# q and k in one interleaved stack buffer, four transfers for a tile, GpSimd additions in halves, and new engine orders in an adaLN transformer block

## The diff under test

`qs` and `ks` become one buffer `kq`, in which k and q of a head stand side by side; the two `qk` buffers become one, with the parts in the order k low, q high, k high, q low. So the pair (q high, k high) and the pair (k low, q high) are each 512 neighbouring elements, and one transfer moves a pair to both stacks. The rows of a head are now: k high with q high (two transfers, row 0), q low with k high (row 1), and k low with q high (row 2). The high and low outputs of the second stage go to halves of `kq`. `add_bias` and `residual` on GpSimd add 256 columns at a time instead of 512, and `add_bias` no longer waits between its additions to `xs`. The order of `work_schedule` and of the instructions of SyncE, GpSimd, ScalarE, VectorE and TensorE is changed in many places; the kinds and the number of products stay.

```diff
-        qs = sb("qs", [P, H // 2, S], F32R)
-        ks = sb("ks", [P, H // 2, S], F32R)
+        kq = sb("kq", [P, H // 2, 2, S], F32R)
+        ks, qs = kq[:, :, 0, :], kq[:, :, 1, :]
...
-        qk = [sb(f"qk{p}", [P, 2, 2 * S], F32R) for p in range(2)]
+        qk = sb("qk", [P, 2, 4 * S], F32R)
+        K_LOW, HIGH, K_HIGH, Q_LOW = 0, S, 2 * S, 3 * S
...
-            st = qs if b % 2 == 0 else ks
-            return [st[:, p * EC:(p + 1) * EC, :] for p in range(2)]
+            half_ = kq[:, b % 2 * EC:(b % 2 + 1) * EC, :, :].rearrange("p h j q -> p (h j) q")
+            return [half_[:, p * EC:(p + 1) * EC, :] for p in range(2)]
...
-                for dst, at, parts in ((qs, 0, (0, 1, 0)), (ks, S, (0, 0, 1))):
-                    for r, p in enumerate(parts):
-                        row = ROWS * hp + DH * r
-                        sp.dma_start(dst[row:row + DH, i0:i0 + HT, :].bitcast(F32),
-                                     qk[p][:, slot, at:at + S].bitcast(F32)).then_inc(stack_in[t], 16)
+                row = ROWS * hp
+                heads = slice(i0, i0 + HT)
+                for dst, at in ((ks, K_HIGH), (qs, HIGH)):
+                    sp.dma_start(dst[row:row + DH, heads, :].bitcast(F32),
+                                 qk[:, slot, at:at + S].bitcast(F32)).then_inc(stack_in[t], 16)
+                for r, at in ((1, K_HIGH), (2, K_LOW)):
+                    sp.dma_start(kq[row + DH * r:row + DH * (r + 1), heads, :, :].bitcast(F32),
+                                 qk[:, slot, at:at + 2 * S].bitcast(F32)).then_inc(stack_in[t], 16)
...
-                link(pool.tensor_tensor(gbias[:, :], gate_k(k)[:, :], bias[:, :], ALU.mult))
+                for c in range(2):
+                    at = slice(c * D // 2, (c + 1) * D // 2)
+                    link(pool.tensor_tensor(gbias[:, at], gate_k(k)[:, at], bias[:, at], ALU.mult))
                 for t in range(QT):
-                    xt = xs[:, QT * b + t, :]
-                    ins = pool.tensor_tensor(xt, xt, gbias[:, :], ALU.add)
-                    if t < QT - 1:
-                        link(ins)
+                    for c in range(2):
+                        at = slice(c * D // 2, (c + 1) * D // 2)
+                        xt = xs[:, QT * b + t, at]
+                        ins = pool.tensor_tensor(xt, xt, gbias[:, at], ALU.add)
...
-                pool.tensor_tensor(xt, xt, tmp, ALU.add).then_inc(x_mid, 1)
+                for c in range(2):
+                    at = slice(c * D // 2, (c + 1) * D // 2)
+                    ins = pool.tensor_tensor(xt[:, at], xt[:, at], tmp[:, at], ALU.add)
+                ins.then_inc(x_mid, 1)
...
                 o = TILE_ORDER.index(t)
                 prev = TILE_ORDER[(o + 2) % 4]
                 if o >= 2 or b:
-                    act.wait_ge(stack_in[prev], 96 * (b + (o >= 2)))
+                    act.wait_ge(stack_in[prev], 64 * (b + (o >= 2)))
...
+            transpose_xn(1, 0)
             v_tile(0, 1)
             max_transpose(0, 0)
-            transpose_xn(1, 0)
             transpose_xn(1, 1)
             gate_products(1)
+            qk_tile(1, 0, 0, 1)
             both_scores(0, 0)
-            qk_tile(1, 0, 0, 1)
+            qk_tile(1, 0, 1, 2)
             both_scores(0, 1)
-            qk_tile(1, 0, 1, 2)
             pv(0, 0)
+            mod_parts(2, modB_in[0], gate_stage[1])
             both_scores(0, 2)
-            mod_parts(2, modB_in[0], gate_stage[1])
+            mod_parts(3, modB_in[1], gate_stage[0])
+            qk_tile(1, 2, 0, 1)
+            both_scores(0, 3)
+            qk_tile(1, 2, 1, 2)
+            max_transpose(0, 1)
             pv(0, 1)
```

More of the change, by code:

```diff
@@ L246, in hparts @@
         def hparts(n):
-            bufs = hT if n < B or n % 2 == 0 else [qk[0][:, :, :].rearrange("p a n -> p (a n)"),
-                                                   qk[1][:, :, :].rearrange("p a n -> p (a n)")]
-            return [t[:, :].rearrange("p (c q) -> p c q", c=KC) for t in bufs]
+            bufs = [t[:, :] for t in hT] if n < B or n % 2 == 0 else [qk[:, 0, :], qk[:, 1, :]]
+            return [t.rearrange("p (c q) -> p c q", c=KC) for t in bufs]
         def gate_k(k):
@@ L383, in ffn_weight @@
                 sp.dma_start(wst[:, i % RING, :], src).then_inc(wffn_in[i % RING], 16)
-            load_gate(0)
             stack(0, 0)
             stack(0, 2)
-            stack(0, 3)
+            load_gate(0)
             load_proj()
             load_gate(1)
+            save_gates(0)
+            stack(0, 3)
+            load_mod(3)
+            shift(0, 0)
+            load_mod(2)
             stack(0, 1)
[L392 to L395, removed]
             load_x(2)
@@ L398, in _ @@
             stack(1, 0)
+            shift(0, 1)
             load_x(3)
-            shift(0, 1)
             stack(1, 2)
             stack(1, 3)
+            save_gates(1)
             stack(1, 1)
@@ L406, in _ @@
             stack(2, 0)
+            shift(1, 1)
             stack(2, 2)
-            shift(1, 1)
             stack(2, 3)
@@ L411, in _ @@
             shift(2, 0)
+            spread_gate(2)
             stack(3, 0)
@@ L414, in _ @@
             stack(3, 2)
-            save_gates(1)
-            spread_gate(2)
             stack(3, 3)
+            shift(3, 0)
             spread_gate(3)
-            stack(3, 1)
-            shift(3, 0)
             ffn_weight(0)
             ffn_weight(1)
+            stack(3, 1)
             ffn_weight(2)
@@ L430, in _ @@
             ffn_weight(8)
+            ffn_weight(9)
+            ffn_weight(10)
+            ffn_weight(11)
             read_out(sp, "V", B - 1, QT - 1)
@@ L542, in _ @@
             mask_probs(0, 5)
+            mask_probs(0, 6)
+            add_bias(0, bias_p)
+            mask_probs(0, 7)
             rsqrt_var()
-            mask_probs(0, 6)
-            mask_probs(0, 7)
             mask_probs(1, 0)
             mask_probs(1, 1)
-            add_bias(0, bias_p)
             mask_probs(1, 2)
+            add_bias(1, bias_p)
             mask_probs(1, 3)
             residual(0, 0)
-            add_bias(1, bias_p)
+            mask_probs(1, 4)
             residual(0, 1)
-            mask_probs(1, 4)
             mask_probs(1, 5)
@@ L557, in _ @@
             mask_probs(1, 7)
+            rsqrt_var()
             mask_probs(2, 0)
-            rsqrt_var()
[L560 to L565, removed]
+            mask_probs(2, 1)
+            mask_probs(2, 2)
+            residual(1, 0)
+            mask_probs(2, 3)
+            residual(1, 1)
+            mask_probs(2, 4)
+            rsqrt_var()
             mask_probs(2, 5)
             mask_probs(2, 6)
-            rsqrt_var()
+            add_bias(2, bias_p)
             mask_probs(2, 7)
-            add_bias(2, bias_p)
             mask_probs(3, 0)
             mask_probs(3, 1)
-            add_bias(3, bias_p)
+            residual(2, 0)
             mask_probs(3, 2)
             mask_probs(3, 3)
-            residual(2, 0)
             residual(2, 1)
@@ L581, in _ @@
             mask_probs(3, 6)
+            add_bias(3, bias_p)
             mask_probs(3, 7)
             outer_product(0)
-            add_bias(4, bias_b)
             outer_product(1)
@@ L587, in _ @@
             residual(3, 1)
+            add_bias(4, bias_b)
             rsqrt_var()
@@ L632, in qk_high @@
                 if o >= 2 or b:
-                    act.wait_ge(stack_in[prev], 96 * (b + (o >= 2)))
+                    act.wait_ge(stack_in[prev], 64 * (b + (o >= 2)))
                 w = filled(act, "QK", b, t)
                 for j in range(2):
-                    ins = act.activation(qk[0][:, o % 2, j * S:(j + 1) * S], w[:, j * S:(j + 1) * S],
+                    ins = act.activation(qk[:, o % 2, HIGH + j * S:HIGH + (j + 1) * S], w[:, j * S:(j + 1) * S],
                                          ACT.Identity, bias=bias_qk[:, NT * j + t:NT * j + t + 1])
@@ L710, in _ @@
             weights(N_V, N_PROJ)
-            max_rows(0, 0)
             affine(1, 0)
             weights(N_PROJ, N_EARLY)
+            max_rows(0, 0)
             affine(1, 1)
             exps(0, 0)
+            qk_high(1, 0)
             exps(0, 1)
-            qk_high(1, 0)
             pv_out(0, 0)
+            mod_out(2)
             exps(0, 2)
-            mod_out(2)
+            qk_high(1, 2)
+            max_rows(0, 1)
             pv_out(0, 1)
             exps(0, 3)
-            qk_high(1, 2)
-            max_rows(0, 1)
             pv_out(0, 2)
             qk_high(1, 3)
+            pv_out(0, 3)
             exps(0, 4)
-            pv_out(0, 3)
+            exps(0, 5)
             pv_out(0, 4)
-            exps(0, 5)
-            affine(2, 0)
             exps(0, 6)
             qk_high(1, 1)
+            affine(2, 0)
             pv_out(0, 5)
-            pv_out(0, 6)
             max_rows(1, 0)
             exps(0, 7)
+            pv_out(0, 6)
+            pv_out(0, 7)
             affine(2, 1)
```

(246 more changed lines are left out.)

66 lines of the change are left out of this document (24 added, 42 removed), and 41 rows, old and new, of the table order.

## What the kernel has to compute

```python
mod = (silu(c) @ wmod).reshape(4, 6, 1, 512)          # sa, ca, ga, sb, cb, gb; |ga|, |gb| at least 0.25
h = layernorm(x) * (1 + ca) + sa                      # x: 4 x 256 x 512, f32
q, k, v = split(h @ w_attn + b_attn)                  # 32 heads of 16
s = q @ k.T / 16 + slope * (pos_k - pos_q), causal
x = x + ga * (softmax(s) @ v @ w_proj + b_proj)
h = layernorm(x) * (1 + cb) + sb
base = h @ base_w.T + base_b
hidden = h @ A.T                                      # 64 wide
w = top-2 of softmax(h @ router_w.T), 16 experts, renormalised
x = x + gb * (base + 0.5 * sum_e w_e * hidden @ B_e.T)
```

## Baseline

| | before |
|---|---|
| three runs | 341.19, 345.37, 350.82 us (median 345.37) |
| the profiled execution | 341.19 us, span 339.5 us |
| TensorE busy (matmul) | 310.9 us, 92%, 2383 instructions |
| VectorE busy | 231.7 us, 68% |
| ScalarE busy | 126.9 us, 37% |
| GpSimd busy | 116.2 us, 34%, 131 instructions |
| granted TensorE clock, mean | 0.967 |
| transfers | 34.45 MB, mean 101 GB/s |
| chain that ended last | PE 65%, DVE 12%, DMA 10%, SyncE's queue 6% |

### Its profile

One profiled execution on the slowest core, in us unless ns is written; L12 is line 12 of the kernel. 1 busy time (PEld: TensorE's weight loads), 2 busy tenths in 40 slices (PEclk: granted clock), 3 DMA queues, 4 the chain that ended last, 5 costly groups with the idle time before them and its releaser, 6 DMA issues.

```text
span 339.5 us, 6399 instructions
## 1 busy us (share of the span) xinstructions
PE 310.9 (92%) x2383; PEld 237.6 (70%) x2384; DVE 231.7 (68%) x631; ACT 126.9 (37%) x207; POOL 116.2 (34%) x131
## 2 busy tenths in 40 slices
PE   8999897798899999999999996999998999999995
PEld 3478653467687776877777874866776888788883
DVE  1567389666585784776882778698669888858532
ACT  7463005153363353453454432475643302220200
POOL 6303000122131177340304507553537053824700
PEclk9989699989999999999999999699999999999998
DMA  6998999719757177085245594302400000030201
GB/s 236 383 357 113 116 220 183 250 59 167 124 95 98 32 95 97 21 118 57 50 47 74 90 141 50 123 33 79 135 10 32 33 0 32 33 93 1 95 31 62
DMA packets 24750, 34.45 MB, mean 101 GB/s; under 512 B 3464, under 2 KB 16392, under 8 KB 24464
## 3 DMA queue, kind: packets, MB, share of 16 engines
q1 hardware_dynamic: 24720, 34.05, 48.6%
HBM read 19.08 MB, written 2.11 MB: 62 GB/s over the span
## 4 chain that ended last, share of the span: by engine, by line
PE 65%; DVE 12%; DMA 10%; SPq 6%; issue 4%; ACT 2%; DVEq 0%; ACTq 0%
PE work L1292 7%; PE score L1292 6%; PE score L1294 6%; PE score L1293 6%; PE work L1294 6%; PE work L1293 6%; PE work L1431 6%; PE score L1360 6%; DMA xs<-in_x 4%; SPq L336 3%; DMA qs<-mT 3%; DVE smax L938 3%; DMA ks<-qk 3%; PE work L1451 2%; DVE score L942 2%
## 5 line engine op out<-in xcount | busy, mean ns | idle before, releaser
L519 POOL TENSOR_SCALAR_AFFINE_SELECT arena<-arena 128x512 f32<-128x512 f32 x64 | 39.9, 647 | 119.5 <-ACT arena L673 119.5
L673 ACT ACTIVATE arena<-score 128x1536 f32<-128x1536 f32 x32 | 46.5, 1454 | 40.2 <-PE score L1379 38.4
L938 DVE TENSOR_REDUCE smax<-score 128x4 f32<-128x1024 f32 x32 | 39.0, 1220 | 14.1 <-PE score L1367 14.1
L1360 PE MATMUL score<-ks,qs 52*128 52x256 f32 x128 | 35.8, 354 | 5.5 <-DMA qs<-mT 3.8
L1292 PE MATMUL work<-hT,W 128*128 128x256 f32 x128 | 38.9, 304 | 0.8 <-DVE W L897 0.8
L1293 PE MATMUL work<-hT,W 128*128 128x256 f32 x128 | 36.7, 286 | 0.0
L1294 PE MATMUL work<-hT,W 128*128 128x256 f32 x128 | 36.6, 286 | 0.0
L1373 PE MATMUL score<-qs,ks 64*128 64x256 f32 x128 | 35.1, 349 | 0.0
L1360 PEld LDWEIGHTS score<-ks,qs 52*128 52x128 f32 x128 | 24.6, 192 | 12.6 <-issue 10.7
L942 DVE CUSTOM_DVE_ANT_0 score<-score,mask 128x128 f32<-128x128 f32 x128 | 33.0, 319 | 0.0
L1367 PE MATMUL score<-ks,qs 52*128 52x128 f32 x128 | 28.8, 225 | 0.0
(11 more groups left out here) (165 smaller groups left out, 768.9 us busy)
## 6 DMA issues: line engine op xcount, KB each, us to landing
qs<-qk SPq DMA_DIRECT2D x48, 128.0 KB, 4.3
ks<-qk SPq DMA_DIRECT2D x48, 128.0 KB, 5.4
arena<-in_w_mod SPq DMA_DIRECT2D x4, 1024.0 KB, 6.9
xs<-in_x SPq DMA_DIRECT2D x4, 512.0 KB, 8.3
arena<-in_w_qk SPq DMA_DIRECT2D x4, 512.0 KB, 9.9
xs<-in_w_mod SPq DMA_DIRECT2D x2, 1024.0 KB, 9.7
gate<-gate_rows SPq DMA_DIRECT2D x8, 256.0 KB, 4.1
arena<-in_w_b SPq DMA_DIRECT2D x8, 256.0 KB, 2.8
```

Of the source, the lines that this page charges most:

```text
L519: ins = pool.affine_select(out=part, in_=part, compare_op=ALU.is_ge, fill=0.0, base=0, pattern=[[0, GH], [1, P]], channel_multiplier=-1)
L673: act.activation(probs[:, g % 2, :], score[:, 1, :], ACT.Exp, scale=SCORE_SCALE).then_inc(exp_done, 1)
L938: dve.tensor_reduce(smax[:, u, 1, col:col + GH], sc_[:, 0:GH * S].rearrange("p (h k) -> p h k", h=GH), AX_X, ALU.max)
L1360: return pe.matmul(s_[:, l * S:(l + 1) * S], qs[rows, i0 + l, P:S], ks[rows, i0 + l, :], start=False, stop=True, skip_group_check=True)
```

## Timing with the edit

The kernel now needs 3.8% more time.

The kernel after took 356.5 us (median of 12 runs, 354.9 to 360.2), the kernel before 344.7 us (median of 12, 341.2 to 350.8). The ratio is 1.0376, with a 95% interval of 1.0329 to 1.0423, or 13 us of 344.7. The medians are of all runs, and a ratio leaves out the runs more than 1.5% above the fastest of the same kernel, so it can differ from the quotient of the two medians.

A forecast was written before the change was run, and what follows sets the result against it. TensorE was taken to bound the kernel, busy 310.9 of 339.5 us; 2 us from transfers, 0 from halved additions, 2 us from orders and 1 us from clock took about 5 us off 345.4 us: 340.5 us, between 333 and 348 us.

The forecast's parts named there:

- fewer transfers: A stack of q and k moves in four transfers instead of six; claimed to gain 2 us in all.
- GpSimd's halves: Halved additions in residual and add_bias on GpSimd, busy 34% and mostly waiting for exponentials; priced at 0.
- new orders and clock: Reordered engine lists: about 2 us from TensorE's waits, about 1 us from an avoided clock drop at 200 to 240 us.
- the pricing of the orders: New orders reclaim part of TensorE's waits on smax (3.8 us), qk (1.9 us), nmax (1.8 us) and the like, say 2 us.
- The rival that I named: VectorE or ScalarE late at a bank TensorE needs, 2 us in each of four batches: 352 us; slower by over 2%: 0.08.
- The piece of the chain around 200 us: Chain from 197.80 us to the landing at 209.07 us, through the stack's issues ahead of the shift's; claimed to lose 1.2 us.
- one clock drop avoided: In the 200 to 240 us stretch, where TensorE idles 5.4 us; claimed to be worth about 1 us.

## Looking back

### Why the prediction was wrong

The forecast was 5 us faster, from 2 us for fewer transfers, nothing for GpSimd's halves, and 3 us for new orders and clock. The kernel got 12 us slower, 356.5 against 344.7 us.

**The main cause is the start of the new orders.** VectorE was given the statistics of batch 1 ahead of the modulation sums of batch 0. The statistics need a load that lands at 21.6 us, so VectorE idled 5.3 us and wrote the sums at 23.3 us instead of 15.6. With this one step put back the kernel took 350.9 us instead of 356.5. SyncE was given the saving of the gates ahead of the third stack and the shift. With its first twelve steps put back, and nothing else, it took 351.9 us. With both, 349.1 us: 7.4 us regained of 12 (7 us by the ratios, 1.0376 and 1.0172). The four transfers are the second cause, with about 4 us.

**The step that failed first** was the pricing of the orders. I took the list of waits of before, assumed that new orders could shorten its entries, and counted 2 us of gain. Part of that came: the wait for smax fell from 3.8 to 1.2 us, while the one for nmax grew from 1.8 to 2.5 us. But the diff was not read for new waits. The first lines of VectorE's list and SyncE's list each put a step that needs a late arrival ahead of one that others need early. The rows to price it were in the trace of before: the statistics of batch 1 waited for x until 23.5 us, while modT was written at 15.6 us, a stand of nearly 8 us. The rival that I named had VectorE late at a PSUM bank in each of four batches, 352 us; it had the right engine and the wrong place, since the largest single loss came once, at the start.

**The transfers were given the wrong sign.** The prediction took 1.2 us of issue time saved for each tile as 2 us of gain. The issues were indeed saved: those of a stack take 2.6 us instead of 3.9. But a stack did not land sooner: in batch 0 the first stack, from its first issue to ScalarE's reuse of its source, took 9.2 us with four transfers (25.42 to 34.60 us) and 9.0 us with six (25.54 to 34.53 us), with the same 768 KB moved. Over all sixteen stacks of these two traces the median from first issue to last landing is 9.1 us with four and 8.8 us with six. The piece of the chain around 200 us that was to lose 1.2 us, from the last stack's first issue to the shift's landing, took 11.8 us with four transfers, and 11.3 us both with six and in the kernel before. With old orders and whole additions, the kernel with four transfers took 349.1 us (ratio 1.0129) and with six 344.9 us (0.9955), so the term was a loss of about 4 us in place of a gain of 2. The one with four waited 5.9 us for the shift rows' landings in its profiled run, the one with six 3.5 us. These two profiled runs took 345.8 and 345.2 us and so hold little of the loss. That the four transfers cost the time is shown by the medians; that they do it through the shift's landings fits the traces and is not shown. The Trainium skill, DMA: Bandwidth & Descriptors, section Issuing engines are not separate DMA queues, calls the time to initiate a transfer "usually small relative to the DMA itself"; the traces agree, with 0.6 us for an issue and 7 us to the landing of a 256 KB transfer.

**The clock was sized too small, and its way was missed.** I put 1 us on one clock drop avoided. The span times one minus the granted clock is at most what the lower clock takes. Its median is 18.7 us over the runs of the kernel after, and 12.0, 13.8 and 13.8 us in three later sets of runs of the kernel before. By this estimate some 5 to 7 of the 12 us are clock. TensorE idled 6 us more in the first 100 us, and from 80 to 120 us its granted clock was 0.91 instead of 1.00. With the new buffers, four transfers, halves and all old orders, the same measure is 17.0 against 12.0 us, most of the 5.6 us between its 349.0 and 343.4 us. In that kernel eight gate products took 6.50 us instead of 3.59, though they began at the same time, at a granted clock of 0.50 instead of 1.00. This stretch does not mark the four transfers, though. With six transfers and whole additions the same eight products took 5.28 us, and that kernel was no slower than the kernel before. Between four and six transfers with whole additions the measure differs by 1.5 us (15.4 and 13.9 us), so there the clock is the smaller part of the 4.3 us. The Trainium skill, TensorE: Matmul & The Clock Gate, section What's actually happening, has the clock set by how busy the array has been lately, at 1.2 or 2.4 GHz. The trace agrees on the two levels, 0.50 and 1.00 in that stretch. Of the 7 us ahead of it TensorE was busy 2.9 us where the products were slow and 4.8 us in the kernel before; but with six transfers 4.6 busy us were also followed by a clock of 0.57, so the clock could not have been told from the busy time alone.

**Right:** TensorE stays the busiest engine, 89% of the span, and its matmuls stayed at 2383. For the halved additions no cost can be resolved, as the prediction had it: with them 349.0 us (ratio 1.0168), without 349.1 us (1.0129), though GpSimd was busy 124.9 us in the kernel after instead of 116.2.

**Left open:** the two orders (VectorE's statistics, SyncE's first twelve steps) and the four transfers undone together gave 347.0 us, a ratio of 1.0081. What is left of the change in that kernel is the other new orders and the halves, and 2.8 us over the kernel before. One candidate is that VectorE normalises batch 0 ahead of copying the second part of the modulation; TensorE waits 2.1 us for that copy in the kernel after, and not in the kernel before. It was not run alone. Against it stands that, with four transfers and halves, the kernel with all old orders took 349.0 us and the one with only the two orders put back 349.1 us. Their intervals reach 0.8 to 0.9% to each side, too wide to settle 0.8%.

### What to carry to other kernels

When engines run fixed lists joined by semaphores, check each moved step for what it waits on, and what stands behind it: a step that needs a late load, put ahead of the sums that the first batch needs, cost 5.6 us by itself (4 us by the ratios). Fewer transfers of the same bytes are no gain where landings, not issues, are waited for: a stack took 9.1 us to land with four and 8.8 us with six. Look at what goes out ahead of small urgent transfers: here the last of four of 8 KB took 7.1 us to land behind a stack and a 1 MB load, against 5.0 and 5.2 us on the chain of the kernel before. Price a wait of TensorE with the clock it may lose after it, and look at the granted clock before comparing two traces.

### What the runs showed that I had not expected

One identical program varied by far more than the waits in dispute. The kernel before took 340.4 us at a granted clock of 0.965 and 350.6 us at 0.945 in one set of runs, so one profile does not stand for its kernel: the profiled run with four transfers had 345.8 us, the least of its six, against a median of 349.1. VectorE's statistics of batch 1, moved ahead of the sums and nothing else, made the kernel before slower by 12 us or more in three of four runs and by under 2 us in the fourth, at granted clocks of 0.932 to 0.938 and 0.970.
